# A fused decoder layer: the key copy behind the routing on GpSimd, and unread identity turns in four waits of TensorE

## The chip, the cores and the metric

The kernel runs on one core of one Trainium2 chip. The metric is the device time of one execution in microseconds. The kernel before took 750.02 us (median of three runs, 749.38 to 752.26). TensorE's clock has two levels here, 1.2 and 2.4 GHz; the profile gives the granted clock as a share of the higher one.

## The reference

One pre-norm decoder layer over 32 sequences of 128 tokens with 256 channels, in float32:

```python
x = x + self_attn(layernorm(x))            # 16 heads of 16; softmax over the query axis; A weighs V elementwise
x = x + cross_attn(layernorm(x), ctx)      # 16 heads, band mask |i - j| <= 64, softmax over the keys
x = x + experts(layernorm(x))              # 8 experts, top 2 by softmax, each [256, 256]
```

In the last step the two largest of eight probabilities of a token are found, their sum normalises the two weights, and the output is the weighted sum of the two experts' products, each with its probability added.

## The kernel before

**Tiles and stages.** Two sequences make a group, so there are 16 groups, and each goes through five stages: PROJECT (normalise, queries, keys and values of the self-attention), SELF, CROSS, ROUTE and EXPERTS. The stages are a pipeline: in pass i, stage s works on group i - s. There are 20 passes. Passes 0 to 4 are written out, passes 5 to 15 are one loop, and passes 16 to 19 are written out again. Passes 3 to 15 contain all of key projection, routing and cross-attention. Matrix products take float32 as two parts (a rounded one and the rest) in three products.

**What sets the order.** Each engine has its own instruction list, written out by hand as the order of calls in iteration(i), with orders of their own for passes 0 to 3 and 16 to 18. The engines meet at semaphores alone. An engine works its list strictly in order, so an instruction that waits holds up all behind it.

**Banks.** Seven banks of PSUM go round among 48 users in a fixed order (BANK_USERS, OTHER_ORDERS). Before a user writes, TensorE waits for what emptied the bank's last user: freed_before(i, name) gives that semaphore and its value. The sums of f2, the third of eight expert products, empty the bank that the turn of the next context takes. In pass 17 the user of c0's bank before it is f7; in pass 18 that of the logits' bank is attended.

**GpSimd's list in a pass with everything** (passes 4 to 15): the roots for the normalisations (L510, L512), sum_second (the second experts' sums, L558), weigh_v (L621), residual2 (L515), lay_k1, route_weights, route_spread, route_sum, base, residual1 (L515), deviation2.
- lay_k1 (L578) copies and regroups 128x2048 keys from ks1_in to ks1 as soon as six DMAs have laid them. self_scores(0) of the next pass waits for it.
- route_weights, route_spread and route_sum (L585 to L604) are six operations on 2 to 16 elements a partition. They begin when VectorE's fifteen routing steps are done; the last of these is r_rnorm (L1265), and the sixth and the twelfth are the one-hot comparisons of route_hot (L1244).
- base (L612) starts the output y from x2 and the routed bias. VectorE's first sums (sum_first, L1181) wait for it.

**VectorE's list at the end of such a pass:** route_hot(1), route_norm, the masked maxima of a cross-attention unit (L1157), route_invert (r_rnorm), maxima, add_x1 (L1392), copy_turned(5) (L1166), statistics_x1 (L1081), invert_r (L1416), sum_first(0), aggregate_x1, copy_turned(7), sum_first(1), which holds the sums of f2, normalize2, divide_o2. TensorE's attention products (cross_attend, L1944) read what copy_turned writes.

**TensorE.** A turn is a transpose of a 128x128 tile through the identity (L1833 for whole tensors, L1928 for attention weights); L1983 are the expert products, L1962 the router's, L1884 and L1916 the scores, L1843 and L1855 the projections.

Of the kernel before, what the change touches and what calls it, by code (L numbers as in the profile page):

```python
# [26 lines left out]
P = 128  # L27
# [46 lines left out]
def decoder_layer(nc, x, ctx, wq1, bq1, wk1, bk1, wv1, bv1, wo1, bo1,  # L74
# [76 lines left out]
    with stack:  # L151
# [338 lines left out]
        def _(pool):  # L490
# [27 lines left out]
            def iteration(i):  # L518
# [54 lines left out]
                def lay_k1():  # L573

                    if active(i, PROJECT):
                        wait_alone(pool, laid["k1"], MOVES * 16 * (gp + 1))
                        wait_alone(pool, self_scored, UNITS * gp)
                        nc.gpsimd.tensor_copy(ks1[:].rearrange("r e (g t) -> r e g t", t=8),  # L578
                                              ks1_in[:].rearrange("r g (e t) -> r e g t", t=8)).then_inc(k1_laid, 1)
# [72 lines left out]
                sum_second()  # L652
                weigh_v()
                residual2()
                lay_k1()
                route_weights()
                route_spread()
                route_sum()
                clear_v2()
                base()  # L660
                residual1()
# [1161 lines left out]
        def _(pe):  # L1823
# [38 lines left out]
            def iteration(i):  # L1862
# [104 lines left out]
                def experts_half(h):  # L1967
# [18 lines left out]
                    if not first_half:  # L1986
                        last.then_inc(expert_ready, 1)

                def turn_ctx():
                    if active(i, CROSS):  # L1990
                        pe.wait_ge(c_loaded, 16 * (gc + 1))
                        turn(i, "turn_ctx", c_in)
# [62 lines left out]


                if isinstance(i, int) and i == 0:
                    turn_h1()
                    project_k1(0)
                    project_k1(1)  # L2060
                    project_v1(0)
                    project_q1(0)
                    project_q1(1)
                    project_v1(1)
                    turn_router()
                    return
                if isinstance(i, int) and i == 1:
                    self_scores(0)
# [234 lines left out]
                if isinstance(i, int) and i == 17:  # L2303
                    experts_half(8)
                    turn_ctx()
                    turn_h2()
                    experts_half(9)
                    project_k2(0)
                    project_k2(1)
                    project_out2(0)  # L2310
                    project_out2(1)
                    project_v2(0)
                    project_q2(0)
                    project_q2(1)
                    project_v2(1)
                    experts_half(10)
                    experts_half(11)
                    experts_half(12)
                    experts_half(13)
                    experts_half(14)  # L2320
                    experts_half(15)
                    turn_h3()
                    cross_scores(0)
                    cross_scores(1)
                    route()
                    cross_scores(2)
                    cross_scores(3)
                    cross_turn(0)
                    cross_scores(4)
                    cross_turn(1)  # L2330
                    cross_turn(2)
                    cross_scores(5)
                    cross_attend(0)
                    cross_turn(3)
                    cross_attend(1)
                    cross_attend(2)
                    cross_scores(6)
                    cross_turn(4)
                    cross_scores(7)
                    cross_turn(5)  # L2340
                    experts_half(0)
                    experts_half(1)
                    cross_attend(3)
                    cross_attend(4)
                    cross_turn(6)
                    experts_half(2)
                    experts_half(3)
                    experts_half(4)
                    turn_r()
                    experts_half(5)  # L2350
                    cross_attend(5)
                    cross_turn(7)
                    experts_half(6)
                    cross_attend(6)
                    cross_attend(7)
                    experts_half(7)
                    return
                if isinstance(i, int) and i == 18:
                    experts_half(8)
                    project_out2(0)  # L2360
                    project_out2(1)
                    experts_half(9)
                    experts_half(10)
                    experts_half(11)
                    experts_half(12)
                    experts_half(13)
                    experts_half(14)
                    experts_half(15)
                    turn_h3()
                    route()  # L2370
                    experts_half(0)
                    experts_half(1)
                    experts_half(2)
                    experts_half(3)
                    experts_half(4)
                    experts_half(5)
                    experts_half(6)
                    experts_half(7)
                    return
# [108 lines left out]
```

## Time and profile before

| | |
|---|---|
| median of three runs | 750.02 us |
| the profiled execution | 751.27 us |
| its span, from the first to the last instruction | 749.5 us |
| TensorE products busy | 682.1 us (91%) |
| TensorE weight loads | 570.7 us (76%) |
| VectorE | 632.7 us (84%) |
| ScalarE | 587.8 us (78%) |
| GpSimd | 290.3 us (39%) |
| mean granted clock of TensorE | 0.966 |

The span holds all instructions; 1.77 us of the profiled execution lie around it. The shares are averages over a beginning, a steady stretch and an end that have different limits, so the rows further down are taken from each of these by itself.

### The profile page before, as it was taken

To read this page: it belongs to the slowest core of one execution; us is meant where nothing else is said; L and a number is where in the kernel's file an instruction comes from. 1 tells how busy PE (TensorE), PEld (TensorE's weight loads), DVE (VectorE), ACT (ScalarE), POOL (GpSimd) and SP (SyncE) were. 2 spreads that over 40 slices of the span, in tenths; PEclk is the share of its full clock that TensorE was granted. 3 is DMA by queue.
4 is the path that set the end of the run, shared out by engine and by line. 5 is a ranking of instruction groups with operands and counts; after the bars stand their busy time and mean duration, and the time that the engine had idled before them with its cause. 6 is when DMAs were issued, how large, how long until landed. Compare 5 with 4: busy or idle time off the path is not lost.

```text
span 749.5 us, 21180 instructions
## 1 busy us (share of the span) xinstructions
PE 682.1 (91%) x5954; PEld 570.7 (76%) x5954; DVE 632.7 (84%) x2391; ACT 587.8 (78%) x2578; POOL 290.3 (39%) x440
## 2 busy tenths in 40 slices
PE   0566889999999999999999999999999999999887
PEld 0445777888888788888878787887878787777665
DVE  5566888998889989999898999999898999787753
ACT  2564989798988889797979889797979888793732
POOL 7203131444444433433444543333434544232345
PEclk9758999999999999999999999999999999999898
DMA  6704343233343333332333433332323433302100
GB/s 171 222 3 116 102 140 94 74 96 94 100 115 98 99 112 99 80 95 71 90 99 98 113 98 99 99 95 73 90 79 99 112 98 99 90 26 63 38 1 28
DMA packets 79338, 68.69 MB, mean 92 GB/s; under 512 B 12984, under 2 KB 79296, under 8 KB 79296
## 3 DMA queue, kind: packets, MB, share of 16 engines
q1 hardware_dynamic: 79296, 68.20, 32.6%
q8 instruction: 18, 0.29, 0.2%
q14 instruction: 24, 0.20, 0.1%
HBM read 13.38 MB, written 4.19 MB: 23 GB/s over the span
## 4 chain that ended last, share of the span: by engine, by line
PE 68%; DVE 14%; issue 7%; ACT 4%; SPq 3%; DMA 2%; POOL 1%; DVEq 0%; POOLq 0%; ACTq 0%
PE bank L1983 19%; PE bank L1843 11%; PE bank L1855 8%; PE bank L1928 6%; PE bank L1833 5%; PE bank L1884 4%; PE bank L1916 4%; PE small L1902 4%; PE bank L1944 4%; DVE bank L1157 3%; PE bank L1962 2%; SPq L390 2%; ACT space L700 2%; DVE nmax L1157 2%; DVE h L1094 1%
## 5 line engine op out<-in xcount | busy, mean ns | idle before, releaser
L700 ACT ACTIVATE space<-bank,nmax 128x128 f32<-128x128 f32 x1024 | 368.0, 431 | 40.4 <-DVE nmax L1157 21.0
L700 ACT ACTIVATION_READ_ACCUMULATOR space<-bank,nmax 128x1 f32 x1024 | 266.2, 271 | 0.0
L1983 PE MATMUL bank<-w_experts,turned_h 128*128 128x512 f32 x768 | 213.2, 409 | 0.1
L1983 PEld LDWEIGHTS bank<-w_experts,turned_h 128*128 128x128 f32 x768 | 135.5, 191 | 23.6 <-issue 0.8
L1157 DVE CUSTOM_DVE_ANT_0 bank<-bank,mask 128x128 f32<-128x128 f32 x512 | 132.5, 321 | 7.7 <-PE bank L1916 5.7
L558 POOL TENSOR_TENSOR space<-space 128x256 f32<-128x256 f32 x128 | 95.8, 749 | 17.8 <-ACT space L778 2.0
L1100 DVE TENSOR_REDUCE nmax<-bank 128x4 f32<-128x512 f32 x128 | 86.1, 677 | 1.5 <-PE bank L1884 0.3
L510 POOL TENSOR_SCALAR rstd<-moments 128x2 f32<-128x2 f32 x48 | 10.8, 225 | 187.3 <-DVE moments L1087 187.3
L1928 PE MATMUL bank<-ident,space 128*128 128x128 f32 x512 | 78.4, 282 | 3.4 <-ACT space L700 3.1
L1181 DVE SCALAR_TENSOR_TENSOR space<-bank,r_c,space 128x256 f32<-128x256 f32 x128 | 61.7, 482 | 20.9 <-POOL space L612 12.9
L778 ACT ACTIVATE space<-bank,r_c 128x256 f32<-128x256 f32 x128 | 56.1, 507 | 28.5 <-PE bank L1983 17.9
L621 POOL TENSOR_TENSOR o<-v,w_tok 128x512 f32<-128x512 f32 x16 | 17.7, 1107 | 148.2 <-DMA w_tok<-w_row 148.2
L1157 DVE DVE_READ_ACCUMULATOR2_ANT nmax<- 128x1 f32 x512 | 71.6, 140 | 0.0
L1928 PEld LDWEIGHTS bank<-ident,space 128*128 128x128 f32 x512 | 58.8, 143 | 15.9 <-ACT space L700 8.9
L1884 PE MATMUL bank<-qs,ks 128*128 128x256 f32 x256 | 60.5, 334 | 11.2 <-DMA qs<-q_split 10.0
L1916 PE MATMUL bank<-ks,qs 128*128 128x256 f32 x256 | 60.6, 322 | 4.3 <-DMA qs<-q_split 3.1
L1843 PE MATMUL bank<-turned_in,w_k 128*128 128x256 f32 x384 | 59.0, 301 | 2.9 <-DVE turned_in L1066 2.9
L1843 PEld LDWEIGHTS bank<-turned_in,w_k 128*128 128x128 f32 x384 | 53.6, 204 | 8.0 <-issue 4.7
L1855 PE MATMUL bank<-w_v,turned_in 128*128 128x256 f32 x384 | 57.7, 287 | 0.7 <-ACT space L700 0.7
L1855 PE MATMUL bank<-w_o,turned_o 128*128 128x256 f32 x384 | 53.4, 286 | 3.2 <-DVE turned_o L1066 1.7
L1884 PEld LDWEIGHTS bank<-qs,ks 128*128 128x128 f32 x256 | 40.6, 198 | 18.5 <-DMA qs<-q_split 10.3
L1855 PEld LDWEIGHTS bank<-w_v,turned_in 128*128 128x128 f32 x384 | 51.7, 191 | 2.6 <-issue 1.4
(115 smaller groups left out, 1292.0 us busy)
## 6 DMA issues: line engine op xcount, KB each, us to landing
qs<-q_split SPq DMA_DIRECT2D x192, 128.0 KB, 2.5
ks_in<-k_split SPq DMA_DIRECT2D x96, 128.0 KB, 2.5
ks<-k_split SPq DMA_DIRECT2D x96, 128.0 KB, 2.4
x_in<-in_x SPq DMA_DIRECT2D x16, 256.0 KB, 2.6
c_in<-in_ctx SPq DMA_DIRECT2D x16, 256.0 KB, 2.8
out<-space SPq DMA_DIRECT2D x16, 256.0 KB, 2.3
space<-in_L_ffn_expert_weights SPq DMA_DIRECT2D x3, 512.0 KB, 7.1
w_tok<-w_row SPq DMA_DIRECT2D x64, 4.0 KB
```

The costliest lines, as they stand in the source:

```text
L558: nc.gpsimd.tensor_tensor(y[:, 1, :], y[:, 1, :], scaled[:, e % 4, :], ALU.add)\
L700: last = nc.scalar.activation(e[:, u % SLOTS, hh, b, :], scores[:, col:col + P], ACT.Exp, bias=nmax[:, u, hh * PAIR + b:hh * PAIR + b + 1] ...
L778: nc.scalar.activation(scaled[:, e % 4, :], bank[:, bank_of(f"f{2 * q + 1}"), (e % 2) * D:(e % 2 + 1) * D], ACT.Copy, scale=r_c[:, 1, e:e ...
L1100: nc.vector.tensor_reduce(nmax[:, u, :], scores.rearrange("p (s a) -> p s a", a=P), AX.X, ALU.max, negate=True).then_inc(maxed, 1)
L1157: last = nc.vector.tensor_tensor_reduce(block, block, mask[:], 1.0, MASKED, ALU.add, ALU.min, nmax2[:, u, s:s + 1])
L1181: nc.vector.scalar_tensor_tensor(out=y[:, 0, :], in0=bank[:, bank_of(f"f{2 * q}"), (e % 2) * D:(e % 2 + 1) * D], scalar=r_c[:, 0, e:e + 1] ...
L1843: last = nc.tensor.matmul(bank[:, bank_of(name), m * TOK2:(m + 1) * TOK2], weights[:, wp, c, m * P:(m + 1) * P], turned[:, xp, c, :], star ...
L1855: last = nc.tensor.matmul(bank[:, bank_of(name), b * D:(b + 1) * D], turned[:, xp, c, b * TOK:(b + 1) * TOK], weights[:, wp, b, c, :] if l ...
L1884: last = nc.tensor.matmul(bank[:, bank_of(f"s{u}"), hh * TOK2:(hh + 1) * TOK2], ks1[:, e, :], qs1[:, :, :, t:t + 8], start=True, stop=True)
L1916: last = nc.tensor.matmul(bank[:, bank_of(f"c{u}"), hh * TOK2:(hh + 1) * TOK2], qs2[:, e, :], ks2[:, :, e, :], start=True, stop=True)
L1928: last = nc.tensor.transpose(bank[:, bank_of(f"t{u}"), col:col + P], e2[:, u % SLOTS, hh, b, :], ident[:])
L1983: last = nc.tensor.matmul(bank[:, bank_of(f"f{f}"), :], turned_h3[:, xp, c, b * TOK:(b + 1) * TOK], WE[:, wp, c, col:col + 2 * D], start=( ...
```

## The change

Two things change. In GpSimd's general list (passes 0 to 15, not those with a list of their own) lay_k1 moves from ahead of route_weights to behind route_sum. And TensorE gets a helper, keep_clock(at, name, n): it waits until the bank of user `name` of pass `at` is free, and turns the identity into that bank n times. Nothing reads the result, and the bank's user writes over it. The helper is called four times, with 50, 56, 14 and 14 turns.

```diff
@@ GpSimd, iteration
                 residual2()
-                lay_k1()
                 route_weights()
                 route_spread()
                 route_sum()
+                lay_k1()
                 clear_v2()
                 base()
@@ TensorE, iteration
+                def keep_clock(at, name, n):
+
+                    wait(pe, *freed_before(at, name))
+                    for _ in range(n):
+                        nc.tensor.transpose(bank[:, bank_of(name), 0:P], ident[:], ident[:])
+
@@ TensorE, pass 0
+                    keep_clock(i, "turn_h1", 50)
                     turn_h1()
                     project_k1(0)
...
                     turn_router()
+                    keep_clock(i + 1, "s0", 56)
                     return
@@ TensorE, pass 17
                     turn_h3()
+                    keep_clock(i, "c0", 14)
                     cross_scores(0)
@@ TensorE, pass 18
                     turn_h3()
+                    keep_clock(i, "logits", 14)
                     route()
```

GpSimd in the loop (ks1 and ks1_in are the keys, r_* the routing, space the output y). Before:

```order
L515 TENSOR_TENSOR x1_o2<-x1,brow 128x512 [waits x2_ready,x1_ready]
L147 REGISTER_ALU
L147 REGISTER_ALU [waits laid_k1]
L578 COPY ks1<-ks1_in 128x2048 [waits self_scored]
L584 REGISTER_ALU
L585 TENSOR_TENSOR r_w<-r_top,r_rnorm 128x4 [waits r_step]
```

And in the changed kernel, from the routing's end to base:

```order
L603 TENSOR_TENSOR r_c<-r_eq,r_wh1 128x16 [waits r_tail]
L604 TENSOR_TENSOR r_bias<-r_pw 128x2
L147 REGISTER_ALU
L147 REGISTER_ALU [waits laid_k1]
L578 COPY ks1<-ks1_in 128x2048 [waits self_scored]
L147 REGISTER_ALU [waits bias_routed]
L612 TENSOR_SCALAR space<-x2,r_bias 128x256 [waits stored]
```

The copy with its two waits now stands between the routing's last operation and base; the six routing operations have moved up by one place.

TensorE in pass 17, between the turn of h3 and the first cross scores (second_scaled counts ScalarE's scalings of expert products, laid_k2 and laid_q2 the DMAs of keys and queries):

```order
 L1833 MATMUL bank<-ident,h 128x128 [waits first_summed,ln_done3]
 L1833 MATMUL bank<-ident,h 128x128 x3
+L1993 MATMUL bank<-ident 128x128 [waits second_scaled]
+L1993 MATMUL bank<-ident 128x128 x13
 L1916 MATMUL bank<-ks,qs 128x256 [waits second_scaled,laid_k2,laid_q2]
 L1916 MATMUL bank<-ks,qs 128x256
```

The 14 turns carry one of the three waits that the scores carry, that for the bank.

TensorE in pass 18, between the turn of h3 and the router's products (o2_divided is given when the cross-attention's output has been divided, emptied_turn_h3 when VectorE has the turned h3):

```order
 L1833 MATMUL bank<-ident,h 128x128 [waits first_summed,ln_done3]
 L1833 MATMUL bank<-ident,h 128x128 x3
+L1993 MATMUL bank<-ident 128x128 [waits o2_divided]
+L1993 MATMUL bank<-ident 128x128 x13
 L1962 MATMUL bank<-router_t,turned_h 128x8 [waits o2_divided,emptied_turn_h3]
 L1962 MATMUL bank<-router_t,turned_h 128x8 x11
```

Here too the 14 turns wait for the bank alone, and not for the turned h3.

## Rows read from the trace of the kernel before

**Rows 1.** Stretches: length; busy PE, PEld, DVE, ACT, POOL; PEclk, DMA share, GB/s.
```profile
208.93:249.61 40.68, 40.64 (x375) 34.83 (x374) 36.78 (x149) 35.98 (x163) 17.19 (x27) 1.00 0.36 98
249.61:291.27 41.66, 40.88 (x375) 34.75 (x374) 38.22 (x149) 35.91 (x163) 17.24 (x27) 1.00 0.34 95
```
**Rows 2.** Grouped waits of TensorE: who waited for whom, total us, times, longest.
```profile
PE bank L1944 <- DVE space L1166: 8.0, 10, 0.9
```
**Rows 3.** Timeline of VectorE, passes 5 and 8: start us, us, operation, tile, count.
```profile
212.64 0.17 DVE L1244 SCALAR_TENSOR_TENSOR r_hot<-falling,r_first 128x16 f32<-128x16 f32 x1
213.86 0.16 DVE L1265 RECIPROCAL r_rnorm<-r_norm 128x2 f32<-128x2 f32 x1
220.40 0.99 DVE L1181 SCALAR_TENSOR_TENSOR space<-bank,r_c,space 128x256 f32<-128x256 f32 x2
...
336.63 1.83 DVE L1244 SCALAR_TENSOR_TENSOR r_hot<-falling,r_first 128x16 f32<-128x16 f32 x1
```
**Rows 4.** Timeline of GpSimd, pass 8; in brackets idle time before and its releaser.
```profile
336.54 1.90 POOL L578 CAST ks<-ks_in 128x2048 fp32r<-128x2048 f32 x1 [2.79 <-DMA ks_in<-k_split]
```
**Rows 5.** Timeline of GpSimd, pass 5.
```profile
214.83 0.20 POOL L585 TENSOR_TENSOR r_w<-r_top,r_rnorm 128x4 f32<-128x4 f32 x1
...
216.78 1.86 POOL L612 TENSOR_SCALAR space<-x,r_bias 128x256 f32<-128x256 f32 x2 [0.67 <-POOL r_bias L604]
```
**Rows 6.** Busy time by stretch, the three long stretches at half clock.
```profile
29.70:56.60 26.90, 15.50 (x108) 11.32 (x109) 21.16 (x41) 16.05 (x71) 5.42 (x5) 0.50 0.18 51
698.70:705.10 6.40, 4.96 (x26) 3.75 (x27) 5.51 (x39) 6.40 (x38) 0.00 (x0) 0.50 0.08 26
729.10:735.90 6.80, 6.80 (x23) 5.74 (x23) 3.14 (x17) 0.61 (x4) 2.92 (x7) 0.50 0.11 39
```
**Rows 7.** Timeline of TensorE, the turn of the context behind pass 5.
```profile
221.93 0.65 PE L1833 MATMUL bank<-ident,c_in 128*128 128x128 f32 x4
```
**Rows 8.** Timeline of GpSimd and of VectorE, pass 2.
```profile
95.70 1.89 POOL L578 CAST ks<-ks_in 128x2048 fp32r<-128x2048 f32 x1 [2.98 <-DMA ks_in<-k_split]
...
97.05 0.75 DVE L1081 BATCH_NORM_STATS2 stats<-x 128x6 f32<-128x256 f32 x2
```
**Rows 9.** Chain that ended last, in order of time: start us, us, engine and line.
```profile
345.34 0.44 PE bank L1833 x4
...
702.74 1.09 PE bank L1928 x4
...
704.84 0.79 PE bank L1928 x4
705.63 0.75 ACT space L764
```
**Rows 10.** Timeline of TensorE and of VectorE, passes 0 and 1.
```profile
17.82 1.08 PE L1833 MATMUL bank<-ident,h 128*128 128x128 f32 x4 [17.82 <-DVE h L1094]
...
35.07 1.23 PE L1884 MATMUL bank<-qs,ks 128*128 128x256 f32 x4 [7.42 <-DMA qs<-q_split]
...
38.07 2.48 DVE L1100 TENSOR_REDUCE nmax<-bank 128x4 f32<-128x512 f32 x4
```
**Rows 11.** Timeline of ScalarE and of TensorE, pass 17.
```profile
694.89 0.83 ACT L778 ACTIVATE space<-bank,r_c 128x256 f32<-128x256 f32 x2
...
695.89 0.74 PE L1916 MATMUL bank<-ks,qs 128*128 128x256 f32 x4 [1.60 <-DMA qs<-q_split]
```
**Rows 12.** Timeline of TensorE and of GpSimd, passes 18 and 19.
```profile
721.16 5.07 PE L1983 MATMUL bank<-w_experts,turned_h 128*128 128x512 f32 x21
...
728.73 2.42 PE L1962 MATMUL bank<-router_t,turned_h 128*128 128x8 f32 x12 [1.47 <-DVE turned_h L1066]
731.00 13.68 PE L1983 MATMUL bank<-w_experts,turned_h 128*128 128x512 f32 x48
...
738.53 3.40 POOL L558 TENSOR_TENSOR space<-space 128x256 f32<-128x256 f32 x4
...
745.27 1.59 POOL L558 TENSOR_TENSOR space<-space 128x256 f32<-128x256 f32 x2 [1.18 <-ACT space L778]
```

## The prediction

> **What bounds the kernel now.** I read the grouped waits first, then the kernel pass by pass, and then one pass engine by engine. A pass is one turn of the pipeline, counted from i = 0, and I measure it from TensorE's turn of o1 to the next one. The pass that begins at 208.93 us (i = 5) takes 40.68 us, with TensorE busy for 40.64 of them. The next one (i = 6) takes 41.66, with 40.88 busy [rows 1]. So the steady stretch is bound by TensorE, and still nearly one microsecond of a pass is lost somewhere. The list of waits says where: ten times, never for more than 0.9 us, TensorE's attention products (L1944) wait for VectorE's copy of line 1166 [rows 2]. Ten is the number of passes i = 6 to 15.
>
> Why VectorE is late shows in its own rows. The second one-hot comparison of the routing (L1244, 16 elements a partition) takes 0.17 us at 212.64 and 1.83 us at 336.63 [rows 3]. GpSimd's copy of the keys runs from 336.54 for 1.90 us [rows 4], so the slow comparison ends at 338.46, two hundredths after the copy's end at 338.44. At 212.64 the copy had not begun: in that pass r_w follows it at 214.83 [rows 5], so it began about 212.9. VectorE executes in order, so everything behind the comparison is 1.66 us late, and 0.98 us of that (41.66 less 40.68) reaches TensorE.
>
> The ends are another regime. TensorE runs at half clock (0.50 granted) for 26.90 us near the start, 6.40 us in pass 17 and 6.80 us in pass 18 [rows 6]. In pass 18 nothing but TensorE's expert products is left, so a slow clock is paid in full there.
>
> **The key copy, step by step.** It is moved behind six small routing operations on GpSimd, ahead of base(). Nothing is added. With the comparison at 0.17, the routing ends as in i = 5: r_rnorm is done at 213.86 + 0.16 = 214.02 [rows 3]. There the copy still stood in front and r_w began at 214.83; now it begins at about 214.1. From r_w to the end of r_bias takes 1.28 (214.83 to 216.78 less the 0.67 of waiting) [rows 5]. That gives 215.4. The copy then starts 0 to 0.67 later, I take 0.1, and ends at 217.4; base (1.86) ends at 219.3 where i = 5 had 218.64. This is the new lateness: 0.6 us, with bounds of 0.5 and 1.2.
>
> Who waits for base? VectorE's first expert sums, then, in its order, the sums of f2, which end at 220.40 + 0.99 = 221.39 [rows 3]. They free bank 3, and the turn of the context at 221.93 [rows 7] needs that bank. The slack is 0.54, so a base late by 0.6 costs TensorE 0.1, and by 1.2 about 0.7. I take 0.2, since the copy of line 1166 and the normalisation in the same queue move too. What else is queued behind the copy (residual1, deviation2) shifts by the same 0.6; SP and TensorE ask for k1_laid only in the next pass, after 222.
>
> Does the copy block other VectorE work in its new place? There VectorE runs a sum from PSUM (L1392), line 1166 from PSUM and statistics (L1081). In pass 2 a copy ran from 95.70 to 97.59, and two statistics begun at 97.05, half a microsecond before its end, took 0.75 together [rows 8], which is no stall. I take nothing; the reciprocal of L1416 could lose its share, at most 0.35, in front of a wait for base. The Trainium skill, SBUF — State Buffer, section "SBUF: two separate sides", says that a VectorE operation with two SBUF inputs and a GpSimd operation that reads SBUF exclude each other for a whole instruction. The comparison's two durations agree; by it the three operations in the new place, with at most one SBUF input, are free, which is the sum I use.
>
> So ten passes gain 0.98 - 0.2 = 0.78 each, 7.8 us; the undisturbed passes 4 and 5 lose 0.2 each; pass 3 I leave at zero. **Copy: 7.4 us less**, with ends of 1.6 (ten times 0.98 - 0.7, less 0.7 twice) and 9.8.
>
> **The four fillers.** One turn of a 128x128 tile takes 0.11 us at full clock (four in 0.44 on the chain) [rows 9], so at most 0.22 at half clock.
>
> Fifty turns before the first real work: TensorE's first instruction starts at 17.82 [rows 10], and even 50 x 0.22 = 11 us from the first microseconds on end before that. They cost nothing. I also give them no gain: several idle microseconds still lie between them and 17.82, and after a similar idle stretch (from 27.65 on) the clock was down before 29.7 [rows 6, 10].
>
> 56 turns after the router's: 56 x 0.11 = 6.2 us from 27.65 end at 33.8, and the scores wait for a DMA until 35.07 (7.42 idle) [rows 10]. At half clock they would end by 40.0, and the scores' first reader on VectorE starts at 38.07 [rows 10], so a lost cover costs 2 to 2.7. Faster scores gain nothing, since that reader is busy elsewhere until 38.07; behind it ScalarE's exponentials set the pace and TensorE idles. Zero.
>
> 14 turns before c0 in pass 17: they do not start in the gap they stand in. The bank is the one that f7's scaling frees, and ScalarE does that from 694.89 for 0.83, to 695.72; the scores start at 695.89 [rows 11]. So 14 x 0.11 = 1.5 us lie on the path, 1.4 after the 0.1 that was free. Against it stands the clock: TensorE alone is the chain from 702.74 to 705.63, 2.89 us, nearly all at half clock [rows 6, 9]. At full clock I take 1.6, a gain of 1.3. **Net 0.1 more**, between 1.4 more and 1.3 less.
>
> 14 turns before the logits in pass 18: the bank is free since the division of o2, and TensorE idles 1.47 us until 728.73 [rows 12]. 1.5 us fill just that. If the clock holds, the twelve router products (2.42, half clock) save about 1.0, and the 48 expert products, 13.68 now, take 48 x 0.241 = 11.6 at the price of the 21 in 5.07 [rows 12]. TensorE ends 3.1 earlier. GpSimd then limits a little: its eight sums follow base, which comes 1.0 earlier, at 0.85 each (four in 3.40 from 738.53), so they end at 737.5 + 6.8 = 744.3 where the last now ends at 746.86 [rows 12]. **2.6 us less**; nothing if the clock falls all the same.
>
> **Sum.** The profiled execution took 751.27 us, of which the span is 749.5. 751.27 - 7.4 + 0.1 - 2.6 = 741.4. It lies 1.25 above the median of 750.02, and how the clock falls at the ends may be part of that. I take 741.0.
>
> **Rivals.**
> (B) The bank-3 wait takes the place of the stall. If the copy starts 0.67 after r_bias, the gain is 1.6 instead of 7.4: 747.2. For it: 0.67 is in the trace before base. Against it: that wait is for r_bias itself, which the copy does not need.
>
> (C) The identity turns do not keep the clock up. Then the fillers of passes 0 and 18 do nothing, that of pass 17 costs its 1.4, and the time is 751.27 - 7.4 + 1.4 = 745.3. For it: they are short, and the engine's other turns stand among larger products. Against it: before the rise at 705.1 the engine did 1.88 us of turns (1.09 and 0.79) in the last 2.89 [rows 9]. The Trainium skill, TensorE: Matmul & The Clock Gate, section "Part 4: PE-mode transpose", says that the full clock does not engage for transposes, since they do not count as busy work in the same way. By that rule C is the outcome, by the rise at 705.1 the forecast; the rise does not settle it, since score and attention products ran between the turns.
>
> (D) All goes well: no bank wait (9.8 less), the clock held through passes 17 and 18 with a net gain of 0.9 in 17: 751.27 - 9.8 - 0.9 - 2.6 = 738.0.
>
> (E) Slower: the comparison's stall is not the copy's doing and stays. Then routing comes 1.66 later than above, the copy stands between it and base, the sums of f2 end at 222.0 + 1.66 = 223.7, and TensorE, already 0.98 late at 222.9, waits 0.8 more than before. Over the ten passes that is 8.0 more: 751.27 + 8.0 + 0.1 - 2.6 = 756.8. It decides as soon as base ends over 0.54 + 0.98 = 1.5 us later than in i = 5. Against it: ends that agree within 0.02 us, and i = 5.
>
> **How the numbers follow.** Chances: forecast 0.47 (alone 739 to 744), B 0.14, C 0.14, D 0.18, E 0.06, no clear change for another reason 0.01. B lies mostly within half a percent, and so would B and C together. A measurement of this kernel tells about 0.5% (3.75 us) from no change; faster by more means below 746.3. That holds for the forecast, D, most of C and some of B: 0.81; same 0.13; slower 0.06. The range leaves out the deep end of D, the upper half of B, and E: 736.5 to 747.0.
>
> **What would show it.** Right: L1244 at 0.17 in its second place in all passes; the copy right behind r_bias; passes i = 6 to 15 of about 40.9 us; no wait of L1944 for line 1166, but one of 0 to 0.3 at the turn of the context; the turns of line 1993 in pass 17 starting at f7's release, not before; the granted clock at 1.00 through pass 18; 48 expert products in about 11.6 us. Wrong: a slow VectorE operation at the copy's new place, context turns waiting 0.5 or more, or half clock right behind the fillers.

## The result, and the profile after

The changed kernel takes **741.59 us** (median of four runs, 739.79 to 742.00) where the kernel before, run beside it, takes 751.14 (749.38 to 754.82): a ratio of 0.9862, 95% interval 0.9819 to 0.9905. The profiled execution took 739.79 us (751.27 before), its span is 738.0 (749.5), its mean granted clock 0.968 (0.966). Two executions of one program differ by up to 5.4 us here and by up to 8.6 in the runs below. Part of that shows in the two profiles of one program, e1 and e11 below: they differ by 1.5 us in pass 18 and by 2.6 in pass 3, by how long the clock is at half. The rest isn't traced. So the steps are read from stretches of the trace and the sum from the medians. One execution of a later kernel, the fillers alone, took 1092.83 us at a granted clock of 0.55 and is left out of that kernel's ratio.

The two passes i = 5 and 6 of the changed kernel, in the columns of [rows 1]:

```profile
207.18:247.91 40.73, 40.71 (x374) 34.86 (x373) 36.58 (x149) 36.03 (x163) 17.18 (x27) 1.00 0.36 98
247.91:288.68 40.77, 40.72 (x374) 34.85 (x373) 36.62 (x149) 36.05 (x163) 17.22 (x27) 1.00 0.35 97
```

The second of them, which took 41.66 before, is as short as the first. VectorE's busy time fell from 38.22 to 36.62, by 1.60, nearly all of it the slow comparison, which took 1.68 in this pass before (1.83 in pass 8, which the prediction read) and takes 0.17 now. The wait of [rows 2] stands no longer in the list.

GpSimd in pass 7, the copy in its new place (in brackets idle time before, and its releaser):

```profile
293.86 0.20 POOL L585 TENSOR_TENSOR r_w<-r_top,r_rnorm 128x4 f32<-128x4 f32 x1 [4.35 <-DVE r_rnorm L1265]
...
294.95 0.20 POOL L604 TENSOR_TENSOR r_bias<-r_pw 128x2 f32<-128x2 f32 x1
295.11 1.90 POOL L578 CAST ks<-ks_in 128x2048 fp32r<-128x2048 f32 x1
297.00 1.86 POOL L612 TENSOR_SCALAR space<-x,r_bias 128x256 f32<-128x256 f32 x2
```

VectorE in the same pass:

```profile
292.40 0.17 DVE L1244 SCALAR_TENSOR_TENSOR r_hot<-falling,r_first 128x16 f32<-128x16 f32 x1
...
296.21 0.74 DVE L1081 BATCH_NORM_STATS2 stats<-x 128x6 f32<-128x256 f32 x2
296.87 0.34 DVE L1416 RECIPROCAL rsum<-sum 128x32 f32<-128x32 f32 x1
298.97 1.00 DVE L1181 SCALAR_TENSOR_TENSOR space<-bank,r_c,space 128x256 f32<-128x256 f32 x2 [1.77 <-POOL space L612]
...
300.62 0.99 DVE L1181 SCALAR_TENSOR_TENSOR space<-bank,r_c,space 128x256 f32<-128x256 f32 x2
```

And TensorE's turn of the context:

```profile
301.67 0.66 PE L1833 MATMUL bank<-ident,c_in 128*128 128x128 f32 x4
```

The comparison takes 0.17. The copy follows r_bias with no gap and base follows the copy with none. The first sums wait 1.77 for base; the sums of f2 end at 300.62 + 0.99 = 301.61, and the turn that needs their bank starts 0.06 later, without a wait. No VectorE operation beside the copy is slow.

TensorE's timeline at the four fillers:

```profile
1.68 6.99 PE L1993 MATMUL bank<-ident 128*128 128x128 f32 x50 [1.68 <-POOL ident L494]
17.76 1.11 PE L1833 MATMUL bank<-ident,h 128*128 128x128 f32 x4 [9.09 <-DVE h L1094]
...
27.09 6.33 PE L1993 MATMUL bank<-ident 128*128 128x128 f32 x56
35.04 1.62 PE L1884 MATMUL bank<-qs,ks 128*128 128x256 f32 x10 [1.61 <-DMA qs<-q_split]
38.19 0.58 PE L1884 MATMUL bank<-qs,ks 128*128 128x256 f32 x2 [1.53 <-DVE v L1110]
...
684.60 1.75 PE L1993 MATMUL bank<-ident 128*128 128x128 f32 x14 [1.48 <-ACT space L778]
686.10 0.72 PE L1916 MATMUL bank<-ks,qs 128*128 128x256 f32 x4
...
691.53 1.09 PE L1928 MATMUL bank<-ident,space 128*128 128x128 f32 x4 [1.03 <-ACT r_exp L786]
...
717.51 1.69 PE L1993 MATMUL bank<-ident 128*128 128x128 f32 x14
719.15 1.50 PE L1962 MATMUL bank<-router_t,turned_h 128*128 128x8 f32 x12
720.51 11.53 PE L1983 MATMUL bank<-w_experts,turned_h 128*128 128x512 f32 x48
```

The first turn of h is still at half clock (1.11 for four), the scores at 35.04 are fast but the two behind them wait for v until 38.19. In pass 17 the turns start at ScalarE's release, and a little later the turns of line 1928 run at half clock all the same (1.09). In pass 18 the 48 products take 11.53.

Where the 11.5 us between the two spans came from, by TensorE's turns of o1 (and, for pass 17, which has none, by its turn of o2):

| stretch | before | after | difference |
|---|---|---|---|
| start to o1 of pass 3 | 128.00 | 126.15 | -1.85 |
| passes 3 to 5 | 121.61 | 121.76 | +0.15 |
| passes 6 to 15 | 418.50 | 409.03 | -9.47 |
| o1 of pass 16 to o2 of pass 17 | 44.93 | 46.48 | +1.55 |
| from there to the end | 36.46 | 34.58 | -1.88 |

### The profile page after: what moved, and what is told of

Same layout as the page of the kernel before. It is cut to its first block, busy times and chain, and to the rows that moved or that the text cites. A ratio compares the mean times of both kernels' runs of the same rounds, so it can differ in the third digit from the quotient of the medians.

```text
span 738.0 us, 21447 instructions
## 1 busy us (share of the span) xinstructions
PE 690.2 (94%) x6088; PEld 581.8 (79%) x6088; DVE 615.5 (83%) x2391; ACT 589.0 (80%) x2578; POOL 289.9 (39%) x440
## 4 chain that ended last, share of the span: by engine, by line
PE 76%; DVE 10%; ACT 6%; issue 3%; POOL 1%; SPq 1%; DMA 1%; POOLq 0%; DVEq 0%; ACTq 0%
PE bank L1983 22%; PE bank L1855 11%; PE bank L1843 10%; PE bank L1928 7%; PE bank L1833 5%; PE bank L1916 5%; PE bank L1944 4%; ACT space L700 4%; PE small L1902 4%; PE bank L1884 4%; PE bank L1962 2%; DVE h L1094 2%; DVE stats L1081 1%; DVE nmax L1100 1%; SPq L390 1%
## 5 line engine op out<-in xcount | busy, mean ns | idle before, releaser
L700 ACT ACTIVATION_READ_ACCUMULATOR space<-bank,nmax 128x1 f32 x1024 | 269.0, 275 | 0.0
L1983 PE MATMUL bank<-w_experts,turned_h 128*128 128x512 f32 x768 | 210.7, 406 | 0.1
L1983 PEld LDWEIGHTS bank<-w_experts,turned_h 128*128 128x128 f32 x768 | 133.8, 189 | 23.1 <-issue 0.8
L1855 PEld LDWEIGHTS bank<-w_o,turned_o 128*128 128x128 f32 x384 | 48.6, 189 | 4.8 <-DVE turned_o L1066 2.5
```

What stands on the lines that cost most here:

```text
L700: last = nc.scalar.activation(e[:, u % SLOTS, hh, b, :], scores[:, col:col + P], ACT.Exp, bias=nmax[:, u, hh * PAIR + b:hh * PAIR + b + 1] ...
L1855: last = nc.tensor.matmul(bank[:, bank_of(name), b * D:(b + 1) * D], turned[:, xp, c, b * TOK:(b + 1) * TOK], weights[:, wp, b, c, :] if l ...
L1983: last = nc.tensor.matmul(bank[:, bank_of(f"f{f}"), :], turned_h3[:, xp, c, b * TOK:(b + 1) * TOK], WE[:, wp, c, col:col + 2 * D], start=( ...
```

## Experiments

Diffs against the changed kernel show only what differs. "Before" beside each run is the kernel before on the same chip; runs made beside one another share it.

**1 and 2. The two parts by themselves.**

```diff
# e1_copy_alone: all four keep_clock calls out, the copy in its new place
-                    keep_clock(i, "turn_h1", 50)
...
# e2_fillers_alone: the four calls in, the copy back in its old place
                 residual2()
+                lay_k1()
                 route_weights()
                 route_spread()
                 route_sum()
-                lay_k1()
```

> All four fillers are taken out; the key copy stays behind the routing. Theory (the copy's move is nearly the whole gain): passes 6 to 15 take 40.7 to 40.8 us each, the second one-hot comparison 0.17, and the time is 741 to 743 us, since the fillers' balance was a loss of 1.5 in pass 17 and a gain of 1.9 in pass 18. Without the filler the granted clock is at 0.50 for some 6 us in pass 18, and the 48 expert products take 12.5 to 13.7. Rival (the fillers carry a good part): the passes stay short, but the time is 745 us or more.

> The key copy is back at its old place, ahead of the routing; the four fillers stay. Theory (the copy's move is nearly the whole gain): passes 6 to 15 take 41.7 us, TensorE waits 0.7 to 0.9 for the copy of line 1166 in each, and the time is 749 to 752 us, unlike before by at most 1. Rival (the fillers carry a good part): 747 us or less.

Measured: the copy alone 741.77 us (738.73 to 743.82), ratio 0.9846 (0.9822 to 0.9871); the fillers alone 751.88 (750.58 to 754.69 without the run named above), ratio 0.9999 (0.9983 to 1.0015). Two passes of the copy alone, in the columns of [rows 1]:

```profile
211.45:252.19 40.74, 40.62 (x375) 34.78 (x374) 36.59 (x149) 36.00 (x163) 17.20 (x27) 1.00 0.36 98
252.19:292.90 40.71, 40.69 (x375) 34.84 (x373) 36.56 (x149) 36.03 (x163) 17.20 (x27) 1.00 0.35 97
```

In the waits of the fillers alone the old wait is back:

```profile
PE bank L1944 <- DVE space L1166: 7.8, 10, 0.8
```

The whole gain is the copy's; the four fillers together, with the copy in its old place, are worth nothing that can be measured.

**3. Why the comparison was slow.** The copy stays in its old place and runs over the comparison, but one of the comparison's two inputs is moved to PSUM.

```diff
# e6_one_sbuf_input, against the kernel before
+                        nc.vector.tensor_copy(falling_ps, falling[:])   # once, at the start
...
-  scalar_tensor_tensor(out=r_hot[j][:], in0=falling[:], ...
+  scalar_tensor_tensor(out=r_hot[j][:], in0=falling_ps, ...
```

> The kernel before (copy in its old place, no turns of the identity), with one edit: the table of falling numbers that the comparison L1244 reads is copied to PSUM once at the start, so that this VectorE instruction has one input in SBUF and one in PSUM instead of two in SBUF. Nothing is left out. Theory (it waits because both its inputs are in SBUF while GpSimd copies from SBUF): the second comparison takes 0.16 to 0.35 us although the copy still runs over it, the wait of TensorE for L1166 goes, passes are 40.7 to 40.9 and the time is 741 to 744, as with the copy alone moved (741.77). Rival 1 (the copy holds back any VectorE instruction there, or what is late is a result the comparison waits for): it still takes 1.6 to 1.9 us, passes 41.6 and 750 to 753. Rival 2 (the stall goes over to the next instruction with two inputs in SBUF): the comparison is short, another row behind it takes up to 1.7 us more, and the time is 744 to 752.

Measured: 741.51 us (740.28 to 747.90), ratio 0.9890 (0.9844 to 0.9937), passes 5 to 15 of 40.6 to 40.7 us but for three. The comparison is line 1246 here and the norm behind it (the two columns of r_top added, both in SBUF) line 1260. All 32 comparisons by their line: least, median and greatest duration in ns, first and last start.

```profile
L1246 DVE SCALAR_TENSOR_TENSOR r_hot<-small,r_first x32: 156/173/175, 124.5 to 726.2; 128x16 f32<-128x16 f32 x32
```

None is slow. But that alone doesn't settle it, since from pass 6 on the second comparison now begins 0.02 to 0.17 us ahead of the copy, where it began 0.09 to 0.33 behind it. The first comparison of the pass tells more. Before, it took 0.45 at 250.03 and ended at 250.48 with GpSimd's L515 (249.17 to 250.45); in the changed kernel it still does (0.46 at 289.09). VectorE and GpSimd in the kernel before:

```profile
250.03 0.45 DVE L1244 SCALAR_TENSOR_TENSOR r_hot<-falling,r_first 128x16 f32<-128x16 f32 x1
```

```profile
249.17 1.28 POOL L515 TENSOR_TENSOR x_o<-x,brow 128x512 f32<-128x512 f32 x1
```

Here it takes 0.16 at 331.75, in the middle of that operation (330.88 to 332.16), so VectorE is 0.29 ahead:

```profile
331.75 0.16 DVE L1246 SCALAR_TENSOR_TENSOR r_hot<-small,r_first 128x16 f32<-128x16 f32 x1
```

```profile
330.88 1.28 POOL L516 TENSOR_TENSOR x_o<-x,brow 128x512 f32<-128x512 f32 x1
```

It is so in all twelve passes from 4 to 15: 0.43 to 0.56 before, 0.16 here. And in pass 3 the second comparison and the norm stand one behind the other inside the copy; VectorE and GpSimd from the timelines:

```profile
131.44 0.17 DVE L1246 SCALAR_TENSOR_TENSOR r_hot<-small,r_first 128x16 f32<-128x16 f32 x1
131.53 0.91 DVE L1260 SCALAR_TENSOR_TENSOR r_norm<-r_top 128x2 f32<-128x2 f32 x1
```

```profile
130.53 1.90 POOL L579 CAST ks<-ks_in 128x2048 fp32r<-128x2048 f32 x1 [2.69 <-DMA ks_in<-k_split]
```

With one input in PSUM the comparison passes; the norm, with two in SBUF, ends at 132.44, a hundredth behind the copy. This is the theory. The second rival holds besides, in three passes of those from 5 to 15, where the norm begins 0.02 to 0.07 behind the copy's start:

```profile
293.29 1.89 DVE L1260 SCALAR_TENSOR_TENSOR r_norm<-r_top 128x2 f32<-128x2 f32 x1
```

Two of them, passes 7 and 11, are 0.94 us longer than their neighbours; the third, pass 15, has 43.65, but is the longest of the loop in every kernel. In six other passes the norm starts within 0.014 of the copy and isn't stalled, and there the copy takes 1.91 to 1.94 instead of 1.89 to 1.90. So the price hangs on hundredths of a microsecond between two engines' starts, in the kernel before as here. The moved copy and the moved input together were not tried.

**4. How much room is left behind base.** The copy is executed twice in its new place.

```diff
# e5_copy_twice
-                        nc.gpsimd.tensor_copy(ks1..., ks1_in...).then_inc(k1_laid, 1)
+                        nc.gpsimd.tensor_copy(ks1..., ks1_in...).then_inc(copied, 1)
+                        wait_alone(pool, copied, gp + 1)
+                        nc.gpsimd.tensor_copy(ks1..., ks1_in...).then_inc(k1_laid, 1)
```

> The changed kernel with the key copy made twice, the second behind the first, from the same data to the same place; nothing is left out. In the changed kernel's profile the copy starts 0 us behind r_bias, base ends at 298.86 in pass 7, the sums of f2 end at 301.61 and the turn of the context follows at 301.67. Theory (only 0.06 us of slack is left behind base): the second copy's 1.90 us put base and all behind it later, the turn of the context waits 1.8 to 2.0 us in each of the 13 passes 3 to 15, passes go from 40.75 to 42.6 to 42.8, and the time is 741.6 + 13 x 1.9 = 766 (764 to 769). Rival (the free bank is not what holds TensorE there, or VectorE takes up the delay elsewhere): at most half of it shows, passes below 41.7 and the time 742 to 754.

Measured: 781.55 us (776.11 to 784.73), ratio 1.0392 (1.0344 to 1.0439), 40 us over the changed kernel and 15 over the forecast, whose range ended at 769. TensorE in one pass, from its timeline:

```profile
320.63 0.43 PE L1947 MATMUL bank<-space,v 128*32 128x128 f32 x8 [1.37 <-DVE space L1169]
321.54 0.66 PE L1836 MATMUL bank<-ident,c_in 128*128 128x128 f32 x4 [0.48 <-DVE space L1184]
...
322.72 1.05 PE L1836 MATMUL bank<-ident,h 128*128 128x128 f32 x4
323.43 2.69 PE L1986 MATMUL bank<-w_experts,turned_h 128*128 128x512 f32 x6
```

The windows behind it: length, busy PE, granted clock, DMA share, GB/s.

```profile
320.00:322.00 2.00, 0.89 (x13) 1.00 0.33 79
322.00:324.00 2.00, 2.00 (x11) 0.58 0.15 52
324.00:326.00 2.00, 2.00 (x7) 0.57 0.00 0
```

The delay arrives as forecast, 1.37 + 0.48 = 1.85 us, though most of it at VectorE's copy of line 1169 (1166 before), which stands behind the first sums. What was not forecast: in seven of the eleven passes from 4 to 14 the clock falls behind the gap, and in this one six expert products take 2.69 instead of 1.64. Passes with the fall take 44.1 us, those without 42.8, against 40.75. So a stall of 1.85 us in the steady stretch costs 2.05 or 3.35.

**5 to 7. The fillers at the ends.**

```diff
# e3_copy_last_filler: the copy and the 14 turns of pass 18 alone
-                    keep_clock(i, "turn_h1", 50)
-                    keep_clock(i + 1, "s0", 56)
-                    keep_clock(i, "c0", 14)
# e4_filler_in_gap: as e3, and the 14 turns of pass 17 in a bank that is free earlier
+                    keep_clock(i, "logits", 14)
# e8_first_held: as e3, and 130 turns instead of the 50 in pass 0
+                    keep_clock(i, "turn_h1", 130)
```

> The copy's move and only the filler of pass 18. Theory: pass 17 no longer loses 1.5 us in front of c0, the 48 last expert products take 11.5 at full clock, and the time is 739.5 to 741 us. Rival (the last filler did not hold the clock, it would have held anyway after the shift in time): as with the copy alone, 741 to 743, and the 48 products are fast there too.

> As the run before, and the 14 turns of pass 17 are back, into the bank of the logits, which is free, so that they can start right behind the turn of h3 and end before the DMA lands. Theory: they lie in the gap of 1.5 to 2 us and delay the first cross scores by 0.2 at most, so the time is not above that of the run with the last filler alone; if they hold the clock through pass 17 it is up to 1.3 below, about 739. Rival (the light work behind c0 lets the clock fall all the same, as it did at 690.3): the same time within 0.5 us, with half clock for 6 to 7 us in pass 17.

> The copy in its new place, the 14 turns of the last pass, and the first group made 130 turns instead of 50, so that it lasts from 1.7 to 17.3 to 17.6 us, up to the arrival of h at 17.76; the 56 of the first pass and the 14 of pass 17 are out. Nothing of the result is left out. Theory 1 (the keys' projections, 2.90 us at half clock, are on the way to the first scores): turn of h 0.6 instead of 1.1, the twelve matmuls of the keys and queries 1.6 instead of 2.9 and 1.7, the query transfer and with it the scores start 1.0 to 2.0 us sooner, and the time is 738.0 to 738.9 against 739.71 with the last group alone. Theory 2 (behind the projections the evictions and the transfers set the time): projections short, scores at 34.5 to 35.2, and 739.2 to 740.5. Theory 3 (turns do not hold the clock up to 17.6 or run past the arrival): projections at 2.9 still or the turn of h later than 17.9, and 739.7 to 742.

Measured: e3 739.71 us, ratio 0.9827 (0.9804 to 0.9850); e4 742.28, 0.9867 (0.9842 to 0.9893); e8 740.26, 0.9840 (0.9817 to 0.9863). The medians of these and of the copy alone can hardly be told apart; the stretches can. (e4 came out 2.6 above e3, where one theory had it no higher and the other had it the same; the intervals of the two ratios overlap.)

Pass 18: from the turn of o2 in pass 17 to the span's end, the kernels with its turns take 34.5 to 34.6 us (six of six that keep the kernel's other work as it is), those without take 34.5 to 34.9 in five and 36.4 and 36.5 in two (the kernel before is one). The turns take the long half clock away; it is there in some executions only, and the typical gain is at most 0.3 us.

Pass 17: the three kernels with its turns (e5, with its second copy, left aside) take 46.5 to 46.8 us from o1 of pass 16 to o2 of pass 17, the ten without 44.7 to 46.7, half of them below 45.3. In e4 the turns stand in the gap, the scores come 2.25 us behind the turn of h as before the change (2.19), and the clock falls all the same (granted 0.50 from 692.0 to 702.3):

```profile
685.54 1.69 PE L1993 MATMUL bank<-ident 128*128 128x128 f32 x14
687.35 0.73 PE L1916 MATMUL bank<-ks,qs 128*128 128x256 f32 x4
...
692.79 1.09 PE L1928 MATMUL bank<-ident,space 128*128 128x128 f32 x4 [1.03 <-ACT r_exp L786]
```

Pass 0: 130 turns do hold the clock up to the first work, the twelve products of the keys take 1.66 instead of the 2.90 that they take in e3, and the first scores start at 33.46 instead of 35.13 (e8):

```profile
17.92 0.65 PE L1833 MATMUL bank<-ident,h 128*128 128x128 f32 x4
20.14 1.66 PE L1843 MATMUL bank<-turned_in,w_k 128*128 128x256 f32 x12 [1.58 <-DVE turned_in L1066]
...
33.46 2.50 PE L1884 MATMUL bank<-qs,ks 128*128 128x256 f32 x10 [8.58 <-DMA qs<-q_split]
```

The turn of o1 in pass 2 stands at 89.02 against 90.84 in e3, and the span ends at 739.5 against 741.6: theory 1 in the trace. In the medians it does not show.

**8 to 12. What the first fillers do after all.** Up to o1 of pass 3 the changed kernel was shorter by 1.85 us, nearly all of it (28.6 to 26.8) from o2's turn in pass 2 on, which the prediction's zero for these fillers does not explain.

```diff
# e7_first_fillers: the copy, the 50 and the 56 turns of pass 0
-                    keep_clock(i, "c0", 14)
-                    keep_clock(i, "logits", 14)
# e10_fiftysix_alone: the copy and the 56 ahead of the first scores
# e11_copy_alone_again: the program of e1
# e9_three_groups: the copy, 130 ahead of the turn of h, the 56, the 14 of pass 18
# e12_fiftysix_at_start: the copy and 56 turns ahead of the turn of h
+                    keep_clock(i, "turn_h1", 56)
```

> The copy in its new place and the 50 and 56 turns of the identity in the first pass; those of the last two passes are out. Nothing of the result is left out. Theory (both stand in waits for data, and the matmuls that they speed up wait for data again): the same as the copy alone, 741.77, within 1.0; the scores at about 35.05 and the two matmuls behind them at 38.2 as without the turns. Rival (the clock that is held past 29.7 or the heat of the extra work moves the time): over 1.0 us from 741.77, 740.5 or less where the clock pays, 743 or more where it costs.

> The copy alone in its new place, no turns: the same program as before under this heading, run beside the next two on one chip. In the profiles so far, pass 3 has a wait for the query transfer of 0.7 to 1.4 us at about 117.3 and half clock behind it in every kernel without the 56 turns ahead of the first scores, and neither in the changed kernel and two others that have them. Theory 1 (the turns' holding of the clock carries to pass 3): the wait of pass 3 is here again, its stretch from the second to the third turn of o longer than 28, and 741 to 743. Theory 2 (chance from run to run): it comes and goes, the stretch here may be 26.8 as well.

> The copy in its new place and the 56 turns ahead of the first scores alone; the 50 and the two groups of 14 are out. Nothing of the result is left out. Theory 1 (the 56 turns take away the wait of pass 3 and the half clock behind it): that stretch is 26.8, and the time is 1.5 to 4.5 below the copy alone in the same call. Theory 2 (chance, the turns are worth nothing): within 1.0 of the copy alone, and the stretch may be 26.8 or 31.4.

> The copy in its new place, 130 turns ahead of the turn of h, the 56 ahead of the first scores and the 14 of the last pass; the 14 of pass 17 are out. Nothing of the result is left out. Theory 1 (each group is worth its own: the 130 turns 1.6, as the first scores stood at 33.46 instead of 35.06, the last pass 1.9, the 56 what the run beside this shows): first scores at 33.3 to 33.6 and 1.62 long, and 736 to 738.5, less than the changed kernel's 741.59 and the 739.71 of copy and last group. Theory 2 (what is gained ahead of the first passes is lost in a later wait for a transfer or at half clock): 739 to 742.

> The copy in its new place and 56 turns, as many as ahead of the first scores in the run before, but all at the program's start, in the wait for h (1.7 to about 9); no others. Nothing of the result is left out. In the profiles the instruction queue moves its 16 KB at 114.5 with the copy alone, within the transfers of the queries of pass 3, and the last of these lands 3.7 to 4.2 us after its issue and the first cross scores wait 1.0 to 1.4; with the 56 turns ahead of the first scores it moves them at 109 and there is no such wait. Theory 1 (the added instructions shift the fetch, what they do to the clock in the first passes is worth nothing): the fetch near 114.5 is gone to 107 to 110 here too, no wait of over 0.3 at the cross scores of pass 3, the stretch from the second to the third turn of o is 26.8 to 27.0, and 737 to 739 (ratio 0.982 to 0.985). Theory 2 (the clock held from 29.7 to 38 is what matters): wait and half clock as with the copy alone, the stretch 28.5 to 31.5, and 740.5 to 742.5.

Measured: e7 740.18 us, ratio 0.9856 (0.9832 to 0.9880), not to be told from e1's; its time lies 1.6 below e1's, outside the 1.0 of the theory, its ratio 0.001 above. Run beside one another, e11 741.97 (739.16 to 743.32), ratio 0.9881 (0.9862 to 0.9899); e10 737.92 (735.74 to 738.87), ratio 0.9827 (0.9813 to 0.9841); e9 737.09 (735.56 to 737.41), ratio 0.9818 (0.9804 to 0.9831). So 56 unread turns are worth 4 us in this comparison where I had put zero, and the intervals of e10 and e11 lie apart. The size stays open: e1, the same program as e11, came out at 0.9846, and its interval overlaps e10's; and of the 4.4 us between the profiled spans of e11 and e10 2.4 lie ahead of o1's turn in pass 3, while 1.9 are the half clock of pass 18 (36.4 and 34.5 us to the end), in which the two programs do not differ. In e12, 739.78 (736.16 to 741.36), ratio 0.9839 (0.9803 to 0.9875).

The trace says by what. In e11 the instruction queue (q8) moves 16 KB between 114.5 and 115.0; queue, kind, packets, MB, share of 16 engines in that half microsecond:

```profile
q1 hardware_dynamic: 100, 0.09, 58.5%
q8 instruction: 1, 0.02, 15.5%
```

That is 0.155 x 16 x 0.5 = 1.2 us of one DMA engine's time, 1.3 us behind the issue of the last of the six transfers of the queries of pass 3 (issued from 109.6 to 113.5 in e11). That last one takes 3.7 us to land, the longest of the six (least, median, greatest), and TensorE waits:

```profile
DMA to landing us min/median/max: 2.3/2.4/3.7
```

```profile
PE bank L1916 <- DMA qs<-q_split: 1.0, 1, 1.0
```

Behind that wait the clock falls:

```profile
116.00:120.00 4.00, 3.04 (x21) 0.67 0.13 40
```

All profiles in a table (the stretch of e5 holds the delay of its second copy besides); the stretch is that from o2's turn in pass 2 to o1's in pass 3 (the expectations' "second to third turn of o"):

| kernel | turns added by then | q8 moves at | wait of the cross scores | stretch |
|---|---|---|---|---|
| before, e1, e11, e3 | 0 | 114 to 115 | 0.7, 1.4, 1.0, 1.4 | 28.6, 31.5, 28.9, 31.3 |
| e6, e4 | 0 | 115.5, 116.0 | 0.7, 0.6 | 27.5, 28.6 |
| e8 | 130 | 112.5 | 1.4 | 31.5 |
| after, e2, e7 | 106 | 117.0 to 118.0 | none | 26.8 |
| e10 | 56 | 109.0 | none | 26.9 |
| e12 | 56, all at the start | 110.0 | none | 26.8 |
| e9 | 186 | 108.5 | none | 26.8 |
| e5 | 106 | 122.6 | none | 28.6 |

In the seven profiles that wait, 0.6 to 1.4 us, the move comes 1.2 to 1.3 us behind the issue of the last of the six transfers, and it is this last one that lands late (3.4 to 4.2 us). In four without the wait it comes 3.2 us behind that issue or later, and all six land in at most 2.6. In the other three (e9, e10, e12) it comes 3.4 to 4.3 ahead of it and lengthens the first transfer instead (in e12 the first two), to 3.2 to 3.6 us, and TensorE does not wait. The load of the context, the one other transfer issued near by, is issued 0.72 behind the last of the six in all fourteen, so it does not make the difference. e8 has turns and yet the wait; e12, whose turns stand at the start and leave the clock at half from 36 to 56 us, has the move at 110 and no wait. So it is where the move falls and not the held clock that decides in pass 3, in these fourteen executions: theory 1 of e12, in its stretches. Its median lies between the two theories' ranges and its interval is wide, so the time alone doesn't decide it. That the moved instructions are TensorE's I conclude from what was added, and that a transfer and the move share one engine from the shares; no run shows either by itself.

**A version that beats both kernels** by its times is e9: 737.09 us, its slowest run (737.41) under the fastest of the changed kernel (739.79). The two were not run beside one another, and the two ratios' intervals overlap a little (0.9804 to 0.9831 and 0.9819 to 0.9905). Its 130 turns run to 18.83, past 17.9, where h arrives in e3, and its first scores start at 34.55 where 33.3 to 33.6 was expected; the gain over e10 (0.8) is no more than the intervals allow to be chance.

## Why the prediction was right

The forecast was 741.0 us, 736.5 to 747.0; 741.59 is inside and near, and it is faster by more than half a percent, as expected at 0.81. The sum was closer than its terms: the copy's and the fillers' were off by 1.9 and 2.5 us, opposite ways, so that the median lies within 0.6 of the forecast is in part luck.

- **The cause of the slow comparison: right, and now shown** by experiments 1 to 3. The Trainium skill, SBUF — State Buffer, section "SBUF: two separate sides", states the exclusion for two SBUF inputs against a GpSimd operation that reads SBUF; 0.17 with one input in PSUM and 0.91 to the copy's end with two in SBUF agree with it. Rival E, by which the stall is not the copy's doing, is out: the longest of 32 comparisons in the changed kernel takes 0.56.
- **The copy's gain: mis-sized, 9.3 where 7.4 stood.** The ten passes gained 0.95 each (9.47) and passes 3 to 5 lost 0.15. The step that failed is the 0.2 taken for a wait for bank 3. The copy started 0 behind r_bias, not 0.1, and base moved 0.47 against the pass's start, just under the lower bound of 0.5: it starts 297.00 - 288.68 = 8.32 behind the pass's turn of o1, against 216.78 - 208.93 = 7.85 in i = 5 before [rows 1, 5]. The slack of 0.54 that I had read [rows 3, 7] took it, with 0.06 to spare. Rival B had base 1.2 late, 0.7 more than it was. That the slack ends about there agrees with the doubled copy, which put base some 2.06 later and cost TensorE 1.85. A slip in the prediction's bounds changed nothing: ten times 0.28 less 1.4 is 1.4, where 1.6 stood, so its rival B would read 747.4.
- **50 turns: zero, and their clock gone before the first work, right.** The four turns at 17.76 still take 1.11. One missed choice: enough turns to reach the first work are worth 1.6 us there (e8).
- **56 turns: the clock part right, the term wrong.** The faster scores gain nothing, as argued: the two behind them wait for v until 38.19. But the step "costs nothing, gains nothing" looked at the turns' place alone, and not at the instruction list that they lengthen. Through the moved fetch they are worth about 1.8 in the profiles of the two kernels and 2.1 in those of e11 and e10; the 4 between those medians hold more than that.
- **14 turns in pass 17: the delay right, the give-back wrong.** They started at f7's release (684.60), and the scores came 686.10 - 682.52 = 3.58 behind the turn of h instead of 695.89 - 693.70 = 2.19: 1.39 against the 1.4 forecast. The 1.3 that a faster chain should return did not come: the clock fell in the second of two waits for ScalarE of about 1.0 and stood at half from 690.5 to 697.3. Net 1.55 more in the profiles, about 1.3 against the middle of the kernels without them. 0.1 stood there.
- **14 turns in pass 18: mechanism right, size partly chance.** The clock is 1.00 through pass 18, the 48 products take 11.53 (11.6 forecast) and the end comes 1.88 earlier, where 2.6 stood. But the long half clock that they take away is not in every execution; without it the turns gain 0.3 at most. The kernel before happens to be profiled with it.
- **Rival C by its mechanism is out:** 50 turns raised the clock within themselves (the first 13 take 2.7 us, 0.21 each, the other 37 about 0.11 each), 56 kept it (6.33 us, 0.11 each), 130 held it to the first work (0.65 for four turns), and behind the 14 of pass 18 it stood to the end in all six profiles. The Trainium skill, TensorE: Matmul & The Clock Gate, section "Part 4: PE-mode transpose", says that the full clock does not engage for transposes; for turns of float32 by the identity these durations speak against it.
- The fillers' sum was forecast at 2.5 less and measured at nothing (e2): in the changed kernel's profile -1.85 + 1.55 - 1.88, and the first and the last of these depend on the execution. The copy's 1.9 more and the fillers' missing 2.5 nearly cancel in the forecast.

## What to carry to other kernels

When one small VectorE operation lasts as long as a GpSimd operation beside it and ends with it, look at where its inputs lie; moving the GpSimd operation to a place where VectorE reads from PSUM, or one input to PSUM, removed it here (the second way but for three passes, in which the next operation stalled), and the room behind the new place has to be counted to the tenth of a microsecond. Filler work that keeps a clock up paid here, a little, where it stood in a wait that ended later anyway and dense work followed (pass 18), and cost where it lay on the path (pass 17); it should be judged from several executions, because a fall of the clock is not in all of them. Added instructions, even unread, change when instructions are fetched, so a gain of a few microseconds from them has to be tried with the same number of instructions in another place before it is put down to what they do.

## What the runs showed that I had not expected

- A fetch of 16 KB of instructions 1.2 to 1.3 us behind the issue of the last of six transfers made that one land in 3.4 to 4.2 us where 2.6 at most is had without it. With the half clock behind the wait it cost 0.7 to 4.7 us of a stretch of 26.8. The Trainium skill, Runtime: NRT & Kernel Launch, section "Instruction fetch mechanics", has the refill in blocks of 16 KiB, with which the 0.02 MB of the rows agree, and calls its cost mostly hidden; here it was not. Of the eighteen moves in the kernel before none lies between 222 and 652 us, which is nearly all of the loop (209 to 668).
- Holding TensorE back for 1.85 us in the steady stretch lowered its clock in seven passes of eleven (experiment 4).
- The first comparison of a pass loses 0.29 us to another GpSimd operation in both kernels (experiment 3). I had read the second alone.
